# Block 1's first work in the prologue, and a second key stack built on TensorE

## What was changed

1. Prologue. Block 0's products come ahead of block 1's transposes on TensorE. The load order changes, and the bias and head norms get a semaphore of their own. VectorE takes block 1's products and its sums of squares ahead of block 0's split, and ScalarE takes the roots of block 1's sums. Those roots were made by arithmetic on VectorE between the steps before. ScalarE writes two of the three parts of block 0's query split. Block 0's values are placed behind the first stack of queries.
2. Keys. The stack of group 1 of block 0 is made by a product on TensorE at step 1 and copied by ScalarE behind the exponentials of step 0. Only groups 2 and 3 come by DMA.
3. Filler. TensorE gets products without use (kept_busy) at more places of the prologue.
4. Order between the steps. The averages for the summaries move from steps 8.1 to 14.6 to steps 21.2 to 25.6; block 0's query stacks, block 1's keys, rotation and splits move a little; keys and values of the summaries get a buffer each.

```diff
             block_loaded(0)
             sp.dma_start(consts[:, :], io["consts"]).then_inc(s_const, 16)
+            block_loaded(1)
             sp.dma_start(wqkv, io["f_Wqkv"]).then_inc(s_wqkv, 16)
             sp.dma_start(ln1, io["f_ln1"]).then_inc(s_wqkv, 16)
-            block_loaded(1)
-            sp.dma_start(bqkv, io["f_bqkv"].broadcast_to([P, QKV_W])).then_inc(s_wqkv, 16)
...
             block_loaded(2)
+            sp.dma_start(bqkv, io["f_bqkv"].broadcast_to([P, QKV_W])).then_inc(s_bqkv, 16)
...
-            spread_keys(0, range(1, NKV))
+            spread_keys(0, range(2, NKV))
...
-            block_roots(0)
-            block_roots(1)
-            act.wait_ge(s_wqkv, 16 * 5)
+            deviations(0)
+            normalised(0)
+            deviations(1)
+            act.wait_ge(s_wqkv, 16 * 2)
             act.activation(wqkv, wqkv, ACT.Copy, scale=ln1).then_inc(s_wsc, 1)
             features_copied(0)
-            block_roots(2)
+            normalised(1)
+            deviations(2)
             features_copied(1)
+            normalised(2)
             squared(0)
+            deviations(3)
             features_copied(2)
...
+            normalised(3)
+            squared(1)
+            head_deviations(0)
             features_copied(3)
+            head_deviations(1)
...
+            act.wait_ge(s_qrot, 1)
+            act.activation(qhl[:, :, :, 0, 0, :], rot[:, :, 0:NQ, :], ACT.Copy).then_inc(s_qhi, 1)
+            act.wait_ge(s_qhi, 1)
+            act.activation(qhl[:, :, :, 1, 0, :], qhl_f[:, :, :, 0, 0, :], ACT.Copy).then_inc(s_qhi, 1)
...
+                if k == 0:
+                    act.wait_ge(s_skt, 2)
+                    act.activation(kst[:, 1, 0:TB], ps[:, 6, :], ACT.Copy).then_inc(s_skc, 1)
...
+            kept_busy(3, 5)
             normed_transposed(0)
+            kept_busy(3, 2)
+            qkv_of(0)
             normed_transposed(1)
-            qkv_of(0)
+            kept_busy(3, 2)
             normed_transposed(2)
             qkv_of(1)
+            kept_busy(3, 3)
             normed_transposed(3)
-            pe.wait_ge(s_qkvc, TPB)
-            kept_busy(5, 10)
+            pe.wait_ge(s_qkvc, 2 * TPB)
+            kept_busy(5, 6)
+            pe.wait_ge(s_ssq, 1)
+            kept_busy(5, 8)
+            pe.wait_ge(s_ssq, 2)
+            kept_busy(5, 12)
...
                     elif k == 1:
-                        pe.wait_ge(s_qkvc, 2 * TPB)
+                        keys_stacked(6, 1).then_inc(s_skt, 1)
                     elif k == of_round(1, 0)[0]:
+                        pe.wait_ge(s_skc, 2)
+                    elif k == of_round(2, 0)[0]:
                         pe.wait_ge(s_krep, key_rows(0))
...
-            block_taken(0)
+            statistics(0)
+            normed(0)
+            statistics(1)
+            normed(1)
+            statistics(2)
+            scales(0)
+            dve.wait_ge(s_bqkv, 16 * 3)
+            block_taken(0, range(0, 2))
+            bound_of_scores(0)
+            normed(2)
+            block_taken(0, range(2, 4))
...
             rotated(0, 0)
-            sums_of_squares(0)
             statistics(3)
             bound_of_scores(1)
             normed(3)
+            scales(1)
+            block_taken(1)
+            sums_of_squares(0)
             rotated(0, 1)
+            sums_of_squares(1)
             bound_of_scores(2)
+            keys_split(0)
+            split(0)
+            dve.wait_ge(s_kt, 2)
+            dve.tensor_copy(qst[:, 0, 0:TB], ps[:, 0, :]).then_inc(s_sqc, 1)
             dve.wait_ge(s_vp, 1)
             values_placed(0)
-            dve.wait_ge(s_qksd, 1)
-            keys_split(0)
-            split(0)
-            scales(1)
-            block_taken(1, range(0, 2))
...
-                            + [(at, 8, q) for q, at in enumerate((8.1, 9.3, 10.4, 14.6))] + [(44.3, 9, 0), (45.2, 9, 1), (68.5, 9, 2)])
+                            + [(at, 8, q) for q, at in enumerate((21.2, 22.6, 23.4, 25.6))] + [(44.3, 9, 0), (45.2, 9, 1), (68.5, 9, 2)])
```

More of the change, by code:

```diff
@@ L168, in build @@
         sq_first = r1[:, 0:640].rearrange("p (i d h) -> p i d h", i=TPB, d=QD)
+        sq_second = r1[:, 640:1280].rearrange("p (i d h) -> p i d h", i=TPB, d=QD)
         sq = r2[:, 18560:19200].rearrange("p (i d h) -> p i d h", i=TPB, d=QD)
@@ L199, in build @@
                           for a in (r3r[:, 8704:9216], r3r[:, s0 + 3584:s0 + 4096]))
+        vvb = r3[:, s0 + 5632:s0 + 5888].rearrange("p (j c) -> p j c", j=HC)
         kv_rows = r3[:, s0 + 5120:s0 + 5632]
@@ L357, in build @@
         s_wqkv = sem("qkv_weights_loaded")
+        s_bqkv = sem("projection_bias_and_head_norms_loaded")
+        s_qhi = sem("first_queries_high")
+        s_qrot = sem("first_queries_rotated")
         s_w0 = sem("summary_weights_loaded")
@@ L374, in build @@
         s_xnTc = sem("xnT_copied")
-        s_sel = sem("row_selector_ready")
         s_sq = sem("squared")
@@ L378, in build @@
         s_ksplit = sem("key_splits_ready")
-        s_kt = sem("first_keys_transposed")
+        s_kt = sem("first_keys_and_queries_transposed")
         s_kc = sem("transposed_keys_copied")
-        s_sqt = sem("first_query_stacks_filled")
         s_sqc = sem("first_query_stacks_copied")
@@ L520, in build @@
         LAG = 2
-        key_rows = lambda b: 16 * (NQ - REP) + 16 * NQ * b
+        key_rows = lambda b: 16 * (NQ - 2 * REP) + 16 * NQ * b
         PAIRED = [(a, qb) for qb in range(NB) for a in range(NKV // 2)]
@@ L539, in build @@
             [(at + 2 * n, 2, "QKV", (b, n), None, 0) for b, at in ((2, 10), (3, 14)) for n in range(2)]
-            + [(at, 1, "KEYS", b, None, 0) for b, at in ((1, 5), (2, 25.5), (3, 48))]
-            + [(2 * g - 2, 1, "QUERIES", (0, g), None, 0) for g in range(1, NKV)]
+            + [(at, 1, "KEYS", b, None, 0) for b, at in ((1, 6), (2, 25.5), (3, 48))]
+            + [(at, 1, "QUERIES", (0, g), None, 0) for g, at in ((1, 0), (2, 1), (3, 3))]
             + [(at, 1 if b < 2 else 2, "QUERIES", (b, g), ("KEYS", b), 1) for b, steps in
-               ((1, (8, 12, 16, 19)), (2, (25.6, 33, 45, 52)), (3, (65, 74, 89, 102))) for g, at in enumerate(steps)]
+               ((1, (8, 12, 15.5, 19)), (2, (25.6, 33, 45, 52)), (3, (65, 74, 89, 102))) for g, at in enumerate(steps)]
             + [(27, 1, "KVROWS", 0, ("KEYS", 2), 0), (27, 1, "KV", 0, ("KVROWS", 0), 2), (26, 4, "GMAT", 0, ("KV", 0), 2), (31, 4, "G0", 0, ("KV", 0), 2),
@@ L687, in _ @@
             sp.dma_start(consts[:, :], io["consts"]).then_inc(s_const, 16)
+            block_loaded(1)
             sp.dma_start(wqkv, io["f_Wqkv"]).then_inc(s_wqkv, 16)
             sp.dma_start(ln1, io["f_ln1"]).then_inc(s_wqkv, 16)
-            block_loaded(1)
-            sp.dma_start(bqkv, io["f_bqkv"].broadcast_to([P, QKV_W])).then_inc(s_wqkv, 16)
-            sp.dma_start(qn_bc, io["f_qn"].broadcast_to([P, QD])).then_inc(s_wqkv, 16)
-            sp.dma_start(kn_bc, io["f_kn"].broadcast_to([P, QD])).then_inc(s_wqkv, 16)
             block_loaded(2)
+            sp.dma_start(bqkv, io["f_bqkv"].broadcast_to([P, QKV_W])).then_inc(s_bqkv, 16)
+            sp.dma_start(qn_bc, io["f_qn"].broadcast_to([P, QD])).then_inc(s_bqkv, 16)
+            sp.dma_start(kn_bc, io["f_kn"].broadcast_to([P, QD])).then_inc(s_bqkv, 16)
             block_loaded(3)
@@ L819, in _ @@
             pool.wait_ge(s_const, 16)
-            at = slice(0, 32)
-            step.alone(pool.tensor_copy(selk[at].rearrange("p (j y) -> p j y", j=REP), along(ident[at, at], REP)))
-            pool.sem_inc(s_sel, 1)
+            for at in (slice(0, 32), slice(32, 64)):
+                step.mark(pool.tensor_copy(selk[at].rearrange("p (j y) -> p j y", j=REP), along(ident[at, at], REP)))
+            step.settle()
+            pool.sem_inc(s_pad, 1)
             step.alone(pool.memset(kbd[:, :, :, :], 0.0))
             pool.memset(vbd[:, :, :, :], 0.0).then_inc(s_pad, 1)
-            pool.wait_ge(s_pad, 2)
+            pool.wait_ge(s_pad, 3)
             def rows_scattered(i):
@@ L897, in _, with deviations @@
             step = Steps(act, s_a)
-            def block_roots(b):
+            def deviations(b):
                 at = slice(TPB * b, TPB * b + TPB)
@@ L902, in block_roots, with normalised @@
                 act.activation(sd[:, at], mv[:, at, 1], ACT.Sqrt, bias=LN_EPS).then_inc(s_sd, 1)
+            def normalised(b):
+                at = slice(TPB * b, TPB * b + TPB)
                 act.wait_ge(s_nm, b + 1)
@@ L915, in squared, with head_deviations @@
                 act.wait_ge(s_qkvc, TPB * (b + 1))
-                act.activation(sq_first, qkv[:, b, :, 0:160], ACT.Square).then_inc(s_sq, 1)
-            block_roots(0)
-            block_roots(1)
-            act.wait_ge(s_wqkv, 16 * 5)
+                act.activation((sq_first, sq_second)[b], qkv[:, b, :, 0:160], ACT.Square).then_inc(s_sq, 1)
+            def head_deviations(b):
+                act.wait_ge(s_ssq, b + 1)
```

(94 more changed lines are left out.)

## The program it belongs to

```python
def rmsnorm(x, w):
    ms = jnp.mean(x * x, axis=-1, keepdims=True)
    return w * (x * jax.lax.rsqrt(ms + EPS))
...
h = rmsnorm(x, ln1_w)
q = (h @ Wq + bq).reshape(batch, seq, NQ, HD)      # 16 heads of 8
k = (h @ Wk + bk).reshape(batch, seq, NKV, HD)     # 4 heads of 8
v = (h @ Wv + bv).reshape(batch, seq, NKV, HD)
q = rmsnorm(apply_rope(q, cos, sin), qn_w)
k = rmsnorm(apply_rope(k, cos, sin), kn_w)
scores = jnp.einsum('bthd,bshd->bhts', q, k) / np.sqrt(HD)
scores = jnp.where(causal[None, None], scores, -jnp.inf)
attn = jax.nn.softmax(scores, axis=-1)
out = jnp.einsum('bhts,bshd->bthd', attn, v)
```

## The kernel as it stood

| what | value |
|---|---|
| time, median of three runs | 608.28 us |
| profiled execution: its time, its span | 613.66 us, 611.9 us |
| TensorE (PE) busy | 562.0 us, 92% |
| ScalarE (ACT) busy | 467.5 us, 76% |
| VectorE (DVE) busy | 404.0 us, 66% |
| GpSimd (POOL) busy | 122.7 us, 20% |
| chain that ended last | PE 70%, DVE 15%, ACT 6%, issue 5%, DMA 2% |
| mean granted TensorE clock | 0.983 |

### Its profile

How to read it: one execution, slowest core, us unless ns; L and a number is a source line. 1 busy time by engine, 2 the same in 40 slices (tenths; PEclk the granted TensorE clock), 3 DMA queues, 4 the chain that set the end, 5 groups by cost and what they waited for, 6 DMA issues and landing times.

```text
span 611.9 us, 11173 instructions
## 1 busy us (share of the span) xinstructions
PE 562.0 (92%) x3910; PEld 330.6 (54%) x3910; DVE 404.0 (66%) x1072; ACT 467.5 (76%) x659; POOL 122.7 (20%) x160
## 2 busy tenths in 40 slices
PE   5769999999999999999998899798689999999998
PEld 3324333444443433343324478376468887887887
DVE  5885866576354453586515655789689788798673
ACT  6569998999999999989875356459678687686673
POOL 2043222020110021002700645303011001010010
PEclk9879999999999999999979899999999999999999
DMA  7112002024322220120316220300000000000000
GB/s 232 39 31 70 2 1 70 2 75 127 122 88 104 104 89 2 48 91 10 109 29 208 75 85 36 95 1 1 0 2 1 1 18 1 2 17 1 2 17 18
DMA packets 31174, 30.98 MB, mean 51 GB/s; under 512 B 6912, under 2 KB 21024, under 8 KB 31120
## 3 DMA queue, kind: packets, MB, share of 16 engines
q1 hardware_dynamic: 29872, 27.71, 14.5%
q0 software_dynamic: 1248, 2.57, 1.2%
HBM read 13.44 MB, written 12.89 MB: 43 GB/s over the span
## 4 chain that ended last, share of the span: by engine, by line
PE 70%; DVE 15%; ACT 6%; issue 5%; DMA 2%; SPq 1%; POOL 0%; DVEq 0%; ACTq 0%; POOLq 0%
PE ps L1364 18%; PE ps L1345 9%; PE ps L92 6%; PE ps L94 5%; PE ps L93 5%; PE ps L1667 2%; PE ps L1444 1%; PE ps L1264 1%; PE ps L1542 1%; PE ps L1244 1%; ACT r L977 1%; PE ps L1705 1%; PE ps L1708 1%; SPq L720 1%; PE ps L1436 1%
## 5 line engine op out<-in xcount | busy, mean ns | idle before, releaser
L977 ACT ACTIVATE r<-ps 128x1024 f32<-128x1024 f32 x272 | 258.3, 1036 | 29.3 <-PE ps L1345 26.4
L1364 PE MATMUL ps<-r 128*32 128x512 f32 (+3 forms) x1280 | 148.3, 550 | 0.6 <-DVE r L2092 0.4
L849 POOL TENSOR_SCALAR_AFFINE_SELECT r<-r 128x512 f32<-128x512 f32 (+1 forms) x80 | 46.7, 585 | 215.1 <-ACT r L977 214.8
L1345 PE MATMUL ps<-r2r 32*128 32x512 f32 (+3 forms) x640 | 79.2, 454 | 9.3 <-DMA r2r<-r2r 4.9
L1345 PEld LDWEIGHTS ps<-r2r 32*128 32x128 f32 x640 | 34.7, 185 | 51.8 <-ACT r L977 20.4
L892 POOL TENSOR_TENSOR r<-r 128x512 f32<-128x512 f32 x16 | 22.1, 1381 | 151.5 <-ACT r L1175 130.6
L1364 PEld LDWEIGHTS ps<-r 128*32 128x32 f32 x1280 | 28.0, 109 | 41.6 <-issue 28.5
L94 PE MATMUL ps<-r2r 128*128 128x512 f32 (+1 forms) x104 | 39.0, 375 | 0.0
L93 PE MATMUL ps<-r2r 128*128 128x512 f32 (+1 forms) x88 | 32.8, 372 | 0.0
L827 POOL DMA_INDIRECT rows_by_expert<-r x16 | 17.9, 1116 | 59.8 <-DVE r L2016 55.9
L867 POOL DMA_INDIRECT rows_by_token<-r x23 | 24.6, 1068 | 19.6 <-ACT r L1030 9.9
(11 more groups left out here) (415 smaller groups left out, 1198.0 us busy)
## 6 DMA issues: line engine op xcount, KB each, us to landing
rows_by_expert<-r SPq DMA_DIRECT2D x34, 258.0 KB, 2.4
r2r<-r2r SPq DMA_DIRECT2D x60, 64.0 KB, 2.0
r<-in_f_W SPq DMA_DIRECT2D x1, 2048.0 KB, 9.6
r<-rows_by_expert SPq DMA_DIRECT2D x23, 64.5 KB, 1.9
res<-in_x SPq DMA_DIRECT2D x4, 256.0 KB, 4.2
r<-in_g_h1T SPq DMA_DIRECT2D x1, 1024.0 KB, 5.7
r<-in_g_h2T SPq DMA_DIRECT2D x1, 1024.0 KB, 8.0
r<-rows_by_token SPq DMA_DIRECT2D x4, 256.0 KB, 3.8
```

The source lines that it names most:

```text
L849: pool.affine_select(blk, blk, pattern, ALU.is_ge, nothing, base=0, channel_multiplier=-1).then_inc(s_msk, 1)
L977: act.activation(probs[:, n % PBUFS, :, :], ps[:, b:b + 2, :], ACT.Exp).then_inc(s_exp, 1)
L1345: m = pe.matmul(ps[:, 2 * (n % SBUFS) + h, at:at + TB - query], kst[32 * j:32 * j + 32, group, P * kt:P * kt + P], qst[32 * j:32 * j + 32, ...
L1364: m = pe.matmul(ps[32 * j:32 * j + 32, 6, query:TB], vp[:, kt, group, :], probs[:, (2 * v + j // 2) % PBUFS, j % 2, at:at + TB - query], s ...
```

## Timing with the edit

The edit saved 1.3% of the run time.

The changed kernel takes 600.87 us (median of four runs, 600.14 to 601.45) against 608.47 us before: ratio 0.9871, 95% interval 0.9846 to 0.9895. It is 7.6 us faster. The forecast was 604.0 us with a range from 601.4 to 607.2, so the direction was right and the gain was larger than the range allowed.

A forecast was written before the change was run, and what follows sets the result against it. ScalarE's exponentials were taken to bound the ramp into the attention steps: eighteen without gaps, ending at 47.2 instead of 52.72 us, gain 5.5 us, of which 4.3 is kept; 608.3 - 4.3 = 604.0 us, range 601.4 to 607.2.

The forecast's parts named there:

- The wait for the twelfth key copy goes.: Ramp, first step reading key group 1: TensorE's 4.8 us idle from 30.3 to 35.1, waiting for twelve DMA copies, disappears.
- VectorE's moved work: Ahead of the first scores: block 1's products (twice 0.74 us), its sums of squares (1.23) and about 0.4 us of scales.
- The first exponential at 28.9 us.: Start of the ramp on ScalarE: added and removed work together move the first exponential from 28.6 to 28.9 us.
- Block 1's four products: VectorE, ahead of the first scores: counted as added work there, twice 0.74 us.
- Without gaps they take 18 x 0.98 us: Ramp on ScalarE: eighteen exponentials take 17.7 us plus a 0.6 us copy, 28.9 to 47.2, gaining 5.5 us.
- I keep 4.3 of it: Whole kernel: of the ramp's 5.5 us gain, 4.3 us remain, and everything after the ramp shifts as one.
- steps held up by VectorE: Ramp: VectorE's stacks and splits still hold a step or two, one reason for keeping 4.3 of 5.5 us.
- the averages' new place: 70 to 80 us: averages now stand where VectorE already paces the steps (TensorE idle 1.1 us), a reason to keep less.
- The clock: Ramp, behind TensorE's idle stretch: it runs from 35.1 to 40.0 us at a granted clock of 0.50; no separate gain given.
- The way to the other side: First scores 3 us later, block 2's keys held up another 3, against 5 gained: 609.5 us; chance of slower 0.06.

## Looking back

### Why the prediction was right in direction and too small

The main cause of the measured 7.6 us: the exponentials of the ramp, from the first near 29 us to about 50 us, run almost without a gap. The first eighteen took from 28.62 to 52.72 us before and from 29.19 to 46.44 after; the thirty-second ended at 66.28 before and at 60.56 after, which is 5.7 us. With only the later part of the change undone (the averages' place and the separate buffers) the kernel took 602.36 us, which leaves about 6.0 us to the rest, nearly all of it in the ramp (against 608.3 beside it). The later part gives 1.3 to 1.5 us.

- **"The wait for the twelfth key copy goes."** It went: 4.95 us became a 0.32 us wait for a copy. With group 1's keys copied by DMA again, all else as changed, the kernel took 604.78 us, 3.9 more.
- **That the removal of this wait is what pays** was only half the matter. The second stack alone on the kernel before took 608.70 us: nothing gained. Behind the DMA wait stood another, for VectorE, ahead of the transposes of block 1's keys, and the thirteenth exponential started at 46.32 us with the stack and at 46.87 without. The forecast charged VectorE's moved work to the time before the first scores and never asked what VectorE's row of work between the steps was holding. It was holding as much as the copies.
- **What lifts that second wait** is that VectorE has block 1's keys at 39.0 instead of 44.4 us, that TensorE meets them one step later, and that the last query stack of block 0 is made and copied ahead of them; before, its copy ended 1.3 us behind the keys and TensorE waited for it. With the roots of block 1 back between the steps, and the keys as late as 43.5 us, the kernel took 601.99 us; with the keys met one step earlier and the query stacks at their old steps as well, 606.07. So by these medians the order counts for more than the roots, but which of the two moves does it is not known. Early keys met at the old step were not tried, nor was the new order of the prologue by itself.
- **"The first exponential at 28.9 us."** It was 29.19, and 28.62 before. The split of block 0's keys, which the first scores need, ended on VectorE at 25.34 us instead of 24.68, so the added work was mostly hidden. Of block 1's four products, which the forecast counts as added, two stood ahead of the first scores before too (at 26.68 us). But the hit owes something to luck: with 28 products without use fewer, of which the forecast says nothing, the first exponential started at 30.72.
- **"Without gaps they take 18 x 0.98 us", 5.5 us in all.** Back to back, sixteen of them took 14.95 us, 0.934 each, and the eighteenth ended 6.3 us earlier than before. The next one then waited 0.73 us, and 5.7 us remained. The term was right.
- **"I keep 4.3 of it"** is the step that failed. It took off 1.2 us, for steps held up by VectorE and for the averages' new place. Nothing had to come off: the ramp kept 5.7 us, with TensorE waiting for VectorE only 0.56 us between the first scores and 50 us. And behind the ramp there was a gain where the forecast had a cost: TensorE's waits for VectorE of over 0.5 us between 60 and 110 us fell from 3.34 to 1.37 us in all. The averages' new place and the separate buffers gained 1.3 us alone on the kernel before and cost 1.5 when undone; the rest goes with a query stack moved by half a step, which was not tried alone. Together 5.7 + 2.0 us come close to the measured 7.6.
- **Why the averages' place paid.** The forecast saw that VectorE paced the steps from 70 to 80 us and concluded that more work there must hurt. But TensorE's 1.09 us wait at 75.77 was for one product of VectorE, which ended a row without a gap from 63.90 us on, and the last average and its scaling (1.3 us) stood in that row. VectorE's timeline before:

```profile
65.72 0.66 DVE L1898 TENSOR_REDUCE r<-xnT 128x8 f32<-128x512 f32 x1
66.42 0.59 DVE L1902 TENSOR_SCALAR r<-r 128x31 f32<-128x31 f32 x1
...
74.91 0.74 DVE L1807 SCALAR_TENSOR_TENSOR r<-ps,small,row 128x192 f32<-128x192 f32 x2
```

- **The clock** was named (0.50 behind the idle stretch) and given no price of its own. The added products without use are worth 2.9 us: with 28 fewer the kernel took 603.76 us. TensorE was then busy for 0.71 us of the five from 20 to 25 us, and its granted clock was 0.50 from 25 to 40 us.
- **The way to the other side** adds up to 608.3 + 3 + 3 - 5 = 609.3 us, not 609.5. Neither delay came: the first scores moved by 0.6 us.

The single prices (3.9 for the stack, 2.9 for the products without use, 1.1 for the roots, 1.5 for the late part) add up to more than 7.6 us, since the first three guard the same stretch: taking any one away lets a gap in. What part of the scatter of these medians is clock, part by part, stays open.

### What to carry to other kernels

Before you price a wait, ask what the next instruction behind it waits for. A wait of 4.95 us for a DMA was worth nothing alone and 3.9 us once VectorE, the next to be waited for, was early too; count how many steps are done when the next wait begins, and look whether that number moves. Read the name behind the arrow as well: part of the wait ahead of the keys' transposes was for the copy that frees their PSUM bank, not for the keys. Where an engine in the middle is late, move what nobody waits for behind what somebody waits for, even if that engine is busy there. And when a ramp loses its idle time, look at the granted clock in it and at what TensorE does just ahead of it: here it was 0.50 for 15 us behind an idle stretch and 1.00 behind one filled with products without use.

### What the runs showed of the hardware

- The sixteen back-to-back exponentials of 128x1024 in the changed kernel's ramp are recorded with a median of 1.058 us each (1.017 to 1.113), and together they take 14.95 us: they start (14.95 - 1.02) / 15 = 0.93 us apart, 0.13 us closer than their median duration. The Trainium skill, "ScalarE: Activation LUTs", section "What ACT_TABLE_LOAD costs", says that back-to-back ACTIVATEs overlap by about 93 ns. The trace shows an overlap too, and a somewhat larger one.
- One kernel's executions differ with the granted clock. The changed kernel with the averages early had spans of 598.6, 598.6, 599.7 and 599.8 us at a mean clock of 0.997, and 601.1 and 601.5 us at 0.989. A busy stretch ahead did not always keep the clock: in the trace of that kernel it was 1.00 from 20 to 31 us, with TensorE busy for 8.84 of the 11 us, and 0.70 from 31 to 36, where the changed kernel, busy for 8.85 of the 11, stayed at 1.00.
- VectorE's 128x640 product took 0.82 us in the prologue of the kernel before, with GpSimd idle, and 1.20 us at 40.7 us in the kernel with block 1's roots between the steps, beside two masks of GpSimd. A square of the same shape took 0.82 us at 30.09 us in the kernel before, also beside two, smaller masks. It was not tried apart.
